# The offset of masked scores moved from GpSimd to VectorE, with new lists of steps

## The edit

VectorE itself adds the offset, right behind its multiplication by the mask and ahead of its next step, for all 64 score tiles of S and C; it waits for its own multiplication first. GpSimd's SC steps are gone, and it makes the constant `off_s` once, ahead of its third step. The transfer of the next cross mask and the maximum wait for VectorE's addition. The lists of all engines are replaced; TensorE's new one has the same steps as the old one, whole and in halves, in another order. The lists of VectorE and GpSimd are shown cut:

```diff
@@ PE_ORDERS, first list, its first line; all other lines change too @@
-LN01a KP0Sa QP0Sa V0Sa SC0S0a LN01b ET0 ET1 QP0Sb KP0Sb KP0C SC0S0b V0Sb PT0S00 KP1C PO0S0 V0C PT0S10 OP0Sa
+LN01a QP0Sa LN01b KP0Sa QP0Sb KP0Sb SC0S0a ET0 V0Sb V0Sa ET1 LN11a KP0C SC0S0b PT0S00 KP1C PO0S0 V1C PT0S10
...
@@ DVE_ORDERS, the middle list @@
-ST01 MX1S00 PO1G1 Y0 OP1G ST14 SC0G00 SC0G01 PO1S1 PO1S0 MX0G00 OP1S ST12 MX0G01 SC0G10 SC0G11 MX0G10 MX0G11
-SC1C10 SC1C00 MX1C10 PO0G0 MX1C00 PO0G1 SC0S00 SC0S10 PO1C1 ST11 OP0G MX0S00 PO1C0 MX0S10 OP1C ST13 ST04 PO0S0
-PO0S1 OP0S ST02 SC0C00 SC0C10 Y1 MX0C00 MX0C10 SC1G00 SC1G01 MX1G00 PO0C0 PO0C1 MX1G01 OP0C ST03 SC1G10 SC1G11
-MX1G11 MX1G10 PO1G0 SC1S00 SC1S10 MX1S10
+SC1S10 MX1S00 MX1S10 ST01 PO1G1 Y0 OP1G ST14 SC0G00 SC0G01 PO1S1 PO1S0 MX0G00 OP1S ST12 SC0G11 SC0G10 MX0G10
+MX0G11 MX0G01 SC1C10 SC1C00 MX1C10 MX1C00 SC0S00 MX0S00 PO0G0 PO1C1 PO1C0 SC0S10 PO0G1 MX0S10 OP1C ST13 OP0G
+ST04 PO0S0 ST11 PO0S1 OP0S ST02 SC0C10 SC0C00 Y1 MX0C00 MX0C10 SC1G00 SC1G01 MX1G01 PO0C1 PO0C0 MX1G00 OP0C ST03
+SC1G10 SC1G11 MX1G11 MX1G10 PO1G0 SC1S00
...
@@ POOL_ORDERS, the middle list @@
-XB1M ST11 SC0C00 SC0C10 ST03 SC1S00 XB1G XB0M SC1S10 ST01 ST14 XB1S ST12 SC1C10 XB0G SC1C00 XB1C SC0S00 SC0S10
-ST13 ST04 XB0S ST02 FN1 FN0 XB0C
+FN0 ST03 XB0M ST01 XB1G XB0G XB1S ST14 ST12 XB1C ST13 ST04 XB0S ST11 ST02 FN1 XB0C XB1M
...
@@ -233,8 +230,7 @@
     BANK = {entry[:3]: n % RING for n, entry in enumerate(JOBS)}
     SCORES = [(step, tile) for step, tile in PE if step[0] == "SC"]
     FIRST = {"DVE RB": DVE.index(next(e for e in DVE if e[0][0] == "RB")),
-             "DVE BO": DVE.index(next(e for e in DVE if e[0][0] == "BO")),
-             "POOL SC": POOL.index(next(e for e in POOL if e[0][0] == "SC"))}
+             "DVE BO": DVE.index(next(e for e in DVE if e[0][0] == "BO"))}
 
     with ExitStack() as ctx:
         def sb(name, *free):
@@ -362,7 +358,7 @@
                                        "BO": ["sc", "g"]}.get(step[0], []))]) for s in both]
         scored = made("scores_filled", PE, "SC")
         masked = made("scores_masked", DVE, "SC")
-        offset = made("mask_offset_added", POOL, "SC")
+        offset = made("mask_offset_added", [e for e in DVE if e[0][2:3] != ("G",)], "SC")
         shifted = made("row_max_subtracted", DVE, "MX")
         moments = made("moments_ready", DVE, "ST")
         scaled = made("rstd_ready", POOL, "ST")
@@ -490,7 +486,7 @@
                     load(xin, x_v, x_loaded, s, tile + 1)
                 elif kind == "LC":
                     wait(sp, masked, s, *last_of(masked, s, [(("SC", s, "C", t, k), tile) for t, k in UNITS["C"]]))
-                    wait(sp, offmask, s, "tile", tile)
+                    wait(sp, offset, s, *last_of(offset, s, [(("SC", s, "C", t, k), tile) for t, k in UNITS["C"]]))
                     load(mask_c, mc_v, mc_loaded, s, tile + 1)
                 elif kind == "LG":
                     wait(sp, masked, s, *last_of(masked, s, [(("SC", s, "G", t, k), tile) for t, k in UNITS["G"]]))
@@ -652,9 +648,9 @@
 
             for at, (step, tile) in enumerate(POOL):
                 kind, s = step[:2]
-                if at == FIRST["POOL SC"]:
+                if at == 2:
                     pool.wait_ge(s_load["mask_s"], 16 * BPS)
-                    pre(pool.tensor_scalar(off_s[:], mask_s[:], -1.0, 10000.0, ALU.add, ALU.mult))
+                    pool.tensor_scalar(off_s[:], mask_s[:], -1.0, 10000.0, ALU.add, ALU.mult).then_inc(s_offset, 1)
 
                 def link(ins, n):
 
@@ -704,15 +700,6 @@
                                             gamma[:, :].unsqueeze(1).to_broadcast(shape), ALU.mult), 0)
                     pool.tensor_tensor(res[s][:, part], res[s][:, part], beta[:, :].unsqueeze(1).to_broadcast(shape),
                                        ALU.add).then_inc(finished[s].sem, 1)
-                elif kind == "SC":
-                    a, t, k = step[2:]
-                    off = off_s[:, :] if a == "S" else off_c[s][:, t]
-                    if a == "C":
-                        wait(pool, offmask, s, "tile", tile)
-                    wait(pool, masked, s, step, tile)
-                    v = su[s][:, SLOT[a, t, k], :].rearrange("p (h k) -> p h k", k=SEQ)
-                    pool.tensor_tensor(v, v, off.unsqueeze(1).to_broadcast([P, 16, SEQ]),
-                                       ALU.add).then_inc(offset[s].sem, 1)
 
         @block.vector
         def _(dve):
@@ -832,6 +819,17 @@
                                       scores[:, :, lo:lo + 256].rearrange("p i (h k) -> p i h k", k=SEQ),
                                       m.unsqueeze(1).unsqueeze(1).to_broadcast([P, 4, 4, SEQ]),
                                       ALU.add if a == "G" else ALU.mult).then_inc(masked[s].sem, 1)
+                    if a == "G":
+                        continue
+                    wait(dve, masked, s, step, tile)
+                    if a == "C":
+                        wait(dve, offmask, s, "tile", tile)
+                    elif not tile:
+                        dve.wait_ge(s_offset, 1)
+                    off = off_s[:, :] if a == "S" else off_c[s][:, t]
+                    v = su[s][:, SLOT[a, t, k], :].rearrange("p (h k) -> p h k", k=SEQ)
+                    dve.tensor_tensor(v, v, off.unsqueeze(1).to_broadcast([P, 16, SEQ]),
+                                      ALU.add).then_inc(offset[s].sem, 1)
                 elif kind == "MX":
                     a, t, k = step[2:]
                     wait(dve, masked if a == "G" else offset, s, ("SC", *step[1:]), tile)
```

More of the change, by code:

```diff
@@ L61 @@
-PT0S10 OP1Cb PO0S1 PT0S00 PO0S0 LN13b ET0 LN13a OP0S H11 H13 H10 H12 LN02 Y10 QP0C Y11 SC0C0 Y12 Y13 XT1 QP1G
-PT0C00 LN11 SC1G0 PT0C10 PO0C0 QP1S PO0C1 KP1S SC1G1 KP1G PT1G01 OP0C PT1G00 V1S PO1G0 SC1S0 LN03 PT1G11 PT1G10
-H02 H01 H00 PO1G1 H03 Y00 Y01
-""", """
-Y02 Y03 OP1G XT0 PT1S10 QP0G LN01 PT1S00 SC0G0 PO1S1 PO1S0 KP0C OP1S V0C SC0G1 PT0G00 KP1C LN12 QP0S QP1C V0S
-SC1C0 PT0G01 PT0G11 PT0G10 KP0S PO0G0 PO0G1 PT1C10 SC0S0 V1G PO1C1 OP0G PT1C00 ET1 PO1C0 KP0G PT0S00 OP1C PT0S10
-PO0S0 PO0S1 V1C LN13 OP0S H12 H13 H10 H11 LN02 Y10 QP0C Y11 SC0C0 Y12 Y13 V0G XT1 ET0 QP1G PT0C00 SC1G0 PT0C10
@@ L68 @@
-LN11 PO0C0 PO0C1 V1S PT1G00 OP0C SC1G1 PT1G01 QP1S KP1S LN03 PO1G0 SC1S0 PT1G11 KP1G H00 H03 H01 H02 PT1G10 Y00
-Y01 PO1G1
-""", """
[L71 to L79, removed]
@@ L80 @@
-OP1Ga PO1G1 OP1Gb
+LN01a QP0Sa LN01b KP0Sa QP0Sb KP0Sb SC0S0a ET0 V0Sb V0Sa ET1 LN11a KP0C SC0S0b PT0S00 KP1C PO0S0 V1C PT0S10
+OP0Sa KP1Sa PO0S1 QP1Sa OP0Sb LN02a V0G QP0Ca V1G SC0C0a LN02b LN11b V0C QP0Cb KP0G SC0C0b V1Sb SC1S0a PT0C00
+KP1Sb ET0 PO0C0 QP1Sb KP1G ET1 OP0Ca SC1S0b PT0C10 PT1S00 PO0C1 V1Sa V0C OP0Cb PT1S10 LN03a PO1S0 PO1S1 LN03b
+H01 H00 H03 H02 Y00 Y01 Y02 Y03 OP1Sb XT0 OP1Sa QP0G LN01 SC0G0 KP0C LN12a SC0G1 V0S QP1Ca LN12b QP0S PT0G01
+QP1Cb SC1C0a PT0G10 KP0G PT0G00 PT0G11 SC1C0b KP0S PO0G1 PO0G0 SC0S0 V0G PT1C10 PT1C00 ET0 PO1C1 PO1C0 V1C OP1Ca
@@ new lines @@
+OP1Cb PT0S10 OP0G PO0S1 PT0S00 LN13a LN13b PO0S0 H10 OP0S H11 H13 H12 LN02 Y10 QP0C Y11 SC0C0 Y12 Y13 XT1 QP1G
+LN11 PT0C00 SC1G0 QP1S PT0C10 PO0C0 KP1S PO0C1 SC1G1 KP1G OP0C PT1G01 PT1G00 V1S PO1G0 LN03 SC1S0 PT1G11 H00 H03
+H01 H02 PT1G10 Y00 Y01
+""", """
+PO1G1 Y02 Y03 OP1G XT0 PT1S10 QP0G PT1S00 SC0G0 PO1S1 PO1S0 KP0C OP1S LN01 SC0G1 V0C KP1C LN12 V0S QP1C PT0G10
+SC1C0 KP0S PT0G11 QP0S V1G PT0G00 SC0S0 ET1 PT0G01 PT1C10 PT1C00 PO0G0 PO1C1 PO1C0 PO0G1 PT0S00 OP1C KP0G OP0G
+PT0S10 PO0S0 PO0S1 V1C LN13 OP0S H11 H13 H10 V0G LN02 H12 QP0C Y10 SC0C0 Y11 Y12 Y13 ET0 XT1 QP1G PT0C00 SC1G0
@@ new lines @@
+PT0C10 LN11 PO0C0 PO0C1 SC1G1 KP1S OP0C PT1G01 PT1G00 QP1S V1S LN03 PO1G0 SC1S0 PT1G11 KP1G H03 H00 H01 H02
+PT1G10 Y00 Y01
+""", """
+PO1G1 Y02 Y03 OP1G XT0 PT1S00 QP0G PT1S10 SC0G0 PO1S0 PO1S1 LN01a KP1C OP1S SC0G1 LN01b PT0G01 QP0Sa QP0Sb KP0G
+LN12 KP0C QP1C PT0G10 SC1C0 PT0G11 KP0Sa V0Sb PT0G00 SC0S0a V1G KP0Sb PO0G0 SC0S0b PO0G1 V0C PT1C10 OP0G PT1C00
+PO1C1 PO1C0 V0Sa PT0S10 OP1C PT0S00 PO0S1 PO0S0 OP0Sb LN13 OP0Sa H12 H11 H10 H13 Y10 Y11 LN02a Y12 QP0Ca Y13
+SC0C0a LN02b XT1 ET1 QP0Cb QP1G LN11b SC0C0b LN11a KP1Sb PT0C00 V1Sb QP1Sb SC1G0 PO0C0 V0G QP1Sa PT0C10 OP0Ca
@@ new lines @@
+KP1Sa PO0C1 V1Sa SC1G1 PT1G00 PT1G01 V1C LN03a PO1G0 SC1S0a PT1G10 OP0Cb PT1G11 KP1G PO1G1 H02a H00a H01a OP1G
+LN03b H03a PT1S00 Y00a H01b SC1S0b PO1S0 Y01a Y02a Y03a OP1Sa XT0a KP1C QP0Ga H03b V1G SC0G0 H02b LN12a H00b
+PT1S10 QP1Ca Y00b Y01b Y02b Y03b SC1C0a PT0G01 PO1S1 XT0b PT0G00 QP0Gb OP1Sb SC0G1 PT1C00 PO0G0 LN12b PO1C0
+QP1Cb OP1Ca PT0G11 SC1C0b PT0G10 OP0Ga PO0G1 LN13a PT1C10 OP0Gb PO1C1 H12a H11a OP1Cb H10a H13a Y10a Y11a LN13b
+Y12a Y13a H13b XT1a H11b QP1Ga H10b SC1G0 H12b Y10b Y11b Y12b Y13b XT1b QP1Gb PT1G00 SC1G1 PT1G01 PO1G0 PT1G10
@@ L81 @@
+PT1G11 OP1Ga PO1G1 OP1Gb
 """)
 ACT_ORDERS = ("""
[L84 to L88, removed]
@@ L89 @@
-H12 QP0C XT1 QP1G PT0C00 LN11 PT0C10 PO0C0 PO0C1 QP1S KP1S KP1G PT1G01 PT1G00 V1S Z03 PO1G0 LN03 PT1G11 PT1G10
-H02 H00 H01 H03 PO1G1
```

(59 more changed lines are left out.)

## The program it belongs to

```python
def attention(q, k, v, mask):                      # layer 0, S and C
    scores = jnp.einsum('bhqd,bhkd->bhqk', q, k) / jnp.sqrt(jnp.float32(HD))
    scores = scores * mask - 10000.0 * (1.0 - mask)
    probs = jax.nn.softmax(scores, axis=-1)
    return jnp.einsum('bhqk,bhkd->bhqd', probs, v)
...
x = hidden_states + attention_S(layernorm(x)) @ w_ao + b_ao
x = x + attention_C(layernorm(x), ctx) @ w_co + b_co
x = x + gelu(layernorm(x) @ w1 + b1) @ w2 + b2
...
scores = jnp.einsum('bkgld,bksd->bkgls', q, k) * scale     # layer 1, G
scores = scores + encoder_attention_mask[:, :, None, :, :]
x = layernorm(softmax(scores) @ v @ Wo + bo + x)
```

## Baseline

| | before |
|---|---|
| time, median of 3 runs | 971.06 us (969.37 to 971.9) |
| profiled execution, its time and its span | 971.72 us, span 969.8 us |
| TensorE (PE) busy | 918.6 us (95%), 12238 matmuls |
| VectorE (DVE) busy | 629.1 us (65%), 847 instructions |
| ScalarE (ACT) busy | 638.0 us (66%), 1440 |
| GpSimd (POOL) busy | 387.0 us (40%), 507 |
| chain that ended last | PE 77%, DVE 14%, ACT 3%, issue 2%, POOL 2%, ACT's queue 1% |
| mean granted clock of TensorE | 0.991 of 2.4 GHz |

### Its profile

One profiled execution on the slowest core, in us unless ns is written; L12 is line 12 of the kernel. 1 busy time (PEld: TensorE's weight loads), 2 busy tenths in 40 slices (PEclk: granted clock), 3 DMA queues, 4 the chain that ended last, 5 costly groups with the idle time before them and its releaser, 6 DMA issues.

```text
span 969.8 us, 28449 instructions
## 1 busy us (share of the span) xinstructions
PE 918.6 (95%) x12238; PEld 749.2 (77%) x12238; DVE 629.1 (65%) x847; ACT 638.0 (66%) x1440; POOL 387.0 (40%) x507
## 2 busy tenths in 40 slices
PE   5799999999999999999999999999999999999894
PEld 5677777787778878788788877888787877878682
DVE  5472863768566683947847585676839487384944
ACT  4585764757857666757757677566676687676553
POOL 3353153224634256242562245342552435614432
PEclk9999999999999999999999999999999999999998
DMA  9110001000020001100020000200010000000000
GB/s 254 48 51 1 2 13 42 2 13 2 13 56 2 12 3 40 29 2 12 3 66 2 13 2 10 58 2 13 3 39 21 2 13 3 12 21 2 13 1 23
DMA packets 30757, 22.25 MB, mean 23 GB/s; under 512 B 14503, under 2 KB 29866, under 8 KB 30634
## 3 DMA queue, kind: packets, MB, share of 16 engines
q1 hardware_dynamic: 27952, 20.43, 7.3%
q10 hardware_dynamic: 2682, 0.01, 0.2%
HBM read 16.24 MB, written 4.19 MB: 21 GB/s over the span
## 4 chain that ended last, share of the span: by engine, by line
PE 77%; DVE 14%; ACT 3%; issue 2%; POOL 2%; ACTq 1%; POOLq 0%; DVEq 0%
PE ring L916 26%; PE ring L1083 12%; PE ring L1018 8%; PE ring L1066 7%; PE ring L982 7%; PE scores L1007 6%; DVE su L841 5%; DVE mx L840 3%; PE ring L907 3%; DVE su L831 3%; PE ring L1052 3%; PE ring L1056 2%; PE ring L1037 2%; PE ring L1043 2%; POOL su L714 1%
## 5 line engine op out<-in xcount | busy, mean ns | idle before, releaser
L840 DVE TENSOR_REDUCE mx<-su 128x16 f32<-128x1024 f32 x128 | 154.7, 1209 | 55.6 <-POOL su L714 54.6
L841 DVE TENSOR_TENSOR su<-su,mx 128x1024 f32<-128x1024 f32 x128 | 177.6, 1388 | 4.4
L604 ACT ACTIVATE su<-ring 128x512 f32<-128x512 f32 x256 | 136.9, 601 | 48.6 <-PE ring L1018 47.9
L1018 PE MATMUL ring<-ident,su 128*128 128x128 f32 x1024 | 135.2, 278 | 13.5 <-DVE su L841 12.2
L1018 PEld LDWEIGHTS ring<-ident,su 128*128 128x128 f32 x1024 | 115.0, 142 | 38.6 <-DVE su L841 25.8
L692 POOL TENSOR_SCALAR negm<-mv 128x2 f32<-128x2 f32 (+1 forms) x78 | 15.8, 202 | 310.0 <-DVE mv L818 307.9
L714 POOL TENSOR_TENSOR su<-su,off_c 128x1024 f32<-128x1024 f32 x32 | 75.3, 2364 | 122.2 <-DVE su L831 122.2
L1083 PE MATMUL ring<-w,su 128*128 128x256 f32 x512 | 118.5, 382 | 0.0
L916 PE MATMUL ring<-zT,w 128*128 128x256 f32 (+1 forms) x576 | 116.1, 358 | 0.2 <-ACT zT L565 0.2
L714 POOL TENSOR_TENSOR su<-su,off_s 128x1024 f32<-128x1024 f32 x32 | 75.3, 2363 | 94.9 <-DVE su L831 94.8
L916 PEld LDWEIGHTS ring<-zT,w 128*128 128x128 f32 x576 | 99.4, 190 | 15.6 <-ACT zT L565 2.5
(11 more groups left out here) (153 smaller groups left out, 1692.1 us busy)
## 6 DMA issues: line engine op xcount, KB each, us to landing
xin<-in_x SPq DMA_DIRECT2D x16, 256.0 KB, 2.8
ein<-in_ctx SPq DMA_DIRECT2D x16, 256.0 KB, 2.9
out<-res SPq DMA_DIRECT2D x14, 256.0 KB, 2.2
w<-in_L_xattn_w SPq DMA_DIRECT2D x2, 1024.0 KB, 6.3
mask_c<-in_mask_Bx1xSxS_ff SPq DMA_DIRECT2D x16, 64.0 KB, 2.0
mask_g<-in_mask_Bx1xSxS_ff SPq DMA_DIRECT2D x16, 64.0 KB, 2.5
w_qkv<-in_L_xattn_w_qkv SPq DMA_DIRECT2D x1, 768.0 KB, 5.5
w_kv<-in_L_xattn_w_kv SPq DMA_DIRECT2D x1, 512.0 KB, 7.4
```

What stands on the lines that cost most here:

```text
L604: nc.scalar.activation(su[s][:, SLOT[step[2:]], n * 512:(n + 1) * 512], bank(step, tile, f"p{n}")[:], ACT.Exp).then_inc(by_act[s].sem, 1)
L840: link(dve.tensor_reduce(top, v, AX.X, ALU.max))
L841: dve.tensor_tensor(v, v, top.unsqueeze(2).to_broadcast([P, 16, SEQ]), ALU.subtract).then_inc(shifted[s].sem, 1)
L1018: last = nc.tensor.transpose(b[:, c * P:(c + 1) * P], su[s][:, SLOT[step[2:]], lo:lo + P], ident[:])
```

## Expected

TensorE's own work was taken to bound the middle, which keeps its pace. Savings of 1.1 us in the tail and 1.0 us at the start gave 971.1 - 1.1 - 1.0 = 969.0 us, range 962 to 975.

## Timing with the edit

Faster: a run takes 0.55% less time than it did.

The changed kernel takes 965.31 us (median of 9 runs), the kernel before 971.28 us in the same jobs: 0.9945 of its time, 95% interval 0.9931 to 0.996. The nine runs of the changed kernel lie between 962.9 and 970.4 us. The profiled executions differ by 6.2 us of span, 963.6 against 969.8 us.

The account below looks back on a forecast made before the run.

Parts of the forecast that it names:

- TensorE bounds the middle: From 420 to 540 us TensorE is busy 118.8 of 120 us; the change can win at most about 1% there.
- DVE's load: 64 additions moved to DVE add about 79 us, up to 19 us return; DVE reaches 689 to 708 us.
- The path in the tail: Chain from mask to subtraction in the tail: one addition, 2.38 us on POOL, 1.24 on DVE, 1.1 us shorter.
- The ends: Start and tail of the kernel: about 1 us and 1.1 us less; new order may move them some 3 us either way.
- The strongest way to the other side: First tile's addition delays second's mask on DVE, 1.24 us for 32 pairs; a third waited gives 982 us; small chance.

Follow-up runs that it names:

- Two executions with the same first lists and the same DVE code: The changed kernel, and the same with projection KP0G moved between the four value products of TensorE's middle list (ScalarE's alike): 965.31 and 969.73 us.

## Looking back

### Why the prediction was right in its direction and its range, and where it was off

The kernel's fixed lists have a first part, a middle one that is repeated five times (a turn is one repeat), and a last one. The old lists are those of the kernel before, the new ones those of the changed kernel. Head and tail are the stretches ahead of and behind the five turns.

**The main cause.** The kernel got 6.0 us faster because two things were changed together that each lose alone. Taking the offset's addition from POOL shortens the softmax and frees DVE: with the old lists, and DVE's addition cut to 64 of 1024 columns so that it takes DVE little time, the kernel took 964.5 us against 971.5 us. Doing the whole addition on DVE with the old lists took 990.4 us, 25.9 us more. The new lists take nearly all of this back: 965.3 us. There the same cut of the addition is worth only 3.7 us (961.6 us). The new lists with POOL still adding took 977.3 us, slower than before. So the sum is 971.3 - 7 + 26 - 25 = 965.3 us. All engines' lists changed at once, and which of them pays the 25 us back wasn't tested one by one.

**TensorE bounds the middle, and little is to be won there.** It was forecast that the five middle turns stay as they are. They went from 567.6 to 569.2 us, so in size this holds. It isn't that nothing happened: with the old lists and the short addition a turn fell from 113.5 to 112.7 us, with the whole addition it rose to 115.6 us, and in the changed kernel it is 112.5 us in one turn and 113.7 to 114.5 us in four, in which TensorE stops twice for up to 0.9 us in a row of short matmuls.

**DVE's load.** The forecast was 79 us more for the additions and up to 19 us back from the subtraction if POOL's additions were what slowed it. Measured: 78.6 us more and 20.7 us back, as its mean fell from 1.388 to 1.225 us and its longest from 3.39 to 1.30 us. DVE is busy for 686.8 us, 2 us under the range of 689 to 708. That the blocking comes from POOL's addition was a guess from a mean; the trace of before confirms it, with a subtraction of 3.38 us that ended 1.08 us behind POOL's addition.

**The path in the tail.** From the mask to the end of the subtraction, 1.1 us less was forecast. The chain has 915.51 to 921.68 us before and 912.27 to 917.26 us after: 6.2 and 5.0 us, 1.2 us less.

**The ends, the term that was mis-sized.** 1.1 us was forecast for the tail and 1 us for the head. The tail gave 4.1 us and the head 3.7 us; less the 1.6 us that the middle lost, this is the 6.2 us by which the spans differ. The forecast counted the shorter addition on one chain and put the new order of steps at nothing but some 3 us either way. In the tail the waits just ahead of TensorE's matmuls fell from 12.5 to 9.5 us. The 3 us are waits for ScalarE (5.5 to 2.6 us); those for DVE stayed (7.0 and 6.9 us), where with the new lists and POOL still adding they were 10.0 us. The tail was 199.0 us in that kernel, 197.6 us with the old lists and the short addition, 198.2 us before and 194.1 us with both changes. The head's part isn't all the change's. In the kernel before, TensorE was busy for 2.20 of the 4 us from 158 us on, and from 162 to 166 us its granted clock was 0.61; after, it was 1.00 there. This costs up to (1 - 0.61) x 4 = 1.6 us. Two executions with the same first lists and the same DVE code differ by 3 us in the head (200.3 and 197.3 us), with a mean clock of 0.94 and 0.97 in the first 60 us. Over all runs the mean granted clock is 0.990 to 0.993 for the kernel before and 0.992 to 0.996 for the changed one. As an estimate from the medians, 0.992 and 0.994, 0.002 x 970 = 2 us of the 6 us come with the clock; whether the change brings this or it only happened so isn't shown.

**The strongest way to the other side.** It was that the additions, ahead of the next mask, hold up TensorE, 13 us if a third of them did, and that new lists may prevent it. The size was too low by half (25.9 us with the old lists), and the wait that it named hardly shows: with the whole addition on DVE and the old lists, no matmul of the scores in the five turns waited for a mask. TensorE waited 13.1 us there for other results of DVE (5.8 us for the MLP result, 4.4 us for a residual, 2.9 us for a value product's result), against 2.1 us before. With the addition at the start of the maximum, out of the way of the masks, the old lists took 1006.3 us, longer still. What costs is 1.2 us in any place where DVE's next result is awaited: the MLP result behind two masks, for which TensorE waited 1.15 us a turn, or, with the addition at the maximum, the softmax, for which it waited 17.9 us between 200 and 760 us. The forecast's other half, that the lists decide, is what the runs show most clearly. But it gave no figure for what the lists pay back. The 969.0 us rest on the 25.9 us of DVE's additions being paid back nearly in full, which no row of the kernel before showed: in this the range held by luck.

### What to carry to other kernels

On a core whose TensorE is 99% busy in its middle turns, an engine at 65% isn't free: 64 us more on DVE, the whole additions against short ones, cost 25.9 us in the order of before, and at most 3.7 us in the new one. Judge such a move with the order redone, since the move alone (990.4 us) and the order alone (977.3 us) both say "don't" where the two together say 965.3 us. A short version of the moved work, on the old and on the new order, gives at once what the move is worth and about what its time costs.
